# Four blocks abreast in the count products of the third layer's choice

**Trace summary.** How to read it: one execution, slowest core, us unless ns; L and a number is a source line. 1 busy time by engine, 2 the same in 40 slices (tenths; PEclk the granted TensorE clock), 3 DMA queues, 4 the chain that set the end, 5 groups by cost and what they waited for, 6 DMA issues and landing times. The chain is left out here.

```text
span 2348.1 us, 46445 instructions
## 1 busy us (share of the span) xinstructions
PE 2048.3 (87%) x18109; PEld 1382.5 (59%) x18109; DVE 1367.4 (58%) x3552; ACT 1046.0 (45%) x2492; POOL 606.8 (26%) x718
## 2 busy tenths in 40 slices
PE   4989999977779999699847777927999999999898
PEld 2556666656666677455545545625666666666565
DVE  2027777734455555466467774134966767776677
ACT  4225655632244444222343336324666666666322
POOL 3016920011110000105660005062333333333100
PEclk9989999987869999799955559956999999999999
DMA  2044020021010000511240013120000000000000
GB/s 64 18 30 21 2 38 2 2 56 17 12 53 1 1 1 1 171 34 30 34 128 2 2 40 105 37 78 24 1 1 1 1 1 1 2 1 2 5 15 18
DMA packets 110631, 61.89 MB, mean 26 GB/s; under 512 B 65576, under 2 KB 105040, under 8 KB 109264
## 3 DMA queue, kind: packets, MB, share of 16 engines
q1 hardware_dynamic: 102016, 50.14, 9.4%
q0 software_dynamic: 7680, 8.40, 1.9%
q10 hardware_dynamic: 720, 0.40, 0.1%
HBM read 37.41 MB, written 21.50 MB: 25 GB/s over the span
## 5 line engine op out<-in xcount | busy, mean ns | idle before, releaser
L2988 ACT ACTIVATE l_prob<-l_ps,l_neg_max 128x128 f32<-128x128 f32 (+1 forms) x512 | 208.7, 420 | 49.0 <-DVE l_neg_max L3089 44.4
L1628 ACT ACTIVATE l0a_prob<-l0a_pst 128x1024 f32<-128x1024 f32 x128 | 131.1, 1025 | 119.8 <-PE l0a_pst L1546 119.8
L2873 POOL TENSOR_TENSOR l_prob<-l_prob,l_total 128x256 f32<-128x256 f32 x128 | 78.6, 614 | 374.2 <-DVE l_total L3097 374.2
L1679 DVE TENSOR_REDUCE l0a_peak<-l0a_ps 128x4 f32<-128x1024 f32 x128 | 156.3, 1222 | 15.9 <-PE l0a_ps L1541 13.9
L1541 PE MATMUL l0a_ps<-l0a_k,l0a_q 32*128 32x256 f32 x1024 | 146.5, 406 | 3.0 <-ACT l0a_prob L1628 2.5
L3085 DVE TENSOR_TENSOR l_ps<-l_ps,future 128x512 f32<-128x512 f32 x128 | 89.4, 698 | 98.9 <-PE l_ps L2919 98.7
L1546 PE MATMUL l0a_pst<-l0a_q,l0a_k 32*128 32x256 f32 x1024 | 145.8, 400 | 0.2 <-ACT l0a_prob L1628 0.2
L651 ACT ACTIVATE l0e_hidden<-l0e_ph,l0f_b 128x512 f32<-128x512 f32 x128 | 88.0, 687 | 129.1 <-PE l0e_ph L562 129.0
L572 PEld LDWEIGHTS l0e_py<-l0f_w,l0e_hidden 128*128 128x128 f32 x1024 | 119.7, 192 | 35.0 <-ACT l0e_hidden L651 32.8
L2874 POOL TENSOR_TENSOR l_prob<-l_prob,l_total 128x512 f32<-128x512 f32 x128 | 133.2, 1041 | 0.0
L572 PE MATMUL l0e_py<-l0f_w,l0e_hidden 128*128 128x128 f32 x1024 | 129.8, 280 | 0.3 <-ACT l0e_hidden L651 0.3
(11 more groups left out here) (515 smaller groups left out, 4837.1 us busy)
## 6 DMA issues: line engine op xcount, KB each, us to landing
l_band<-zero SPq DMA_DIRECT2D x16, 272.0 KB, 6.8
x_tok<-in_x_dram SPq DMA_DIRECT2D x2, 2048.0 KB, 8.0
l2f_w<-in_L_ffn_w_dram SPq DMA_DIRECT2D x2, 2048.0 KB, 9.9
l_rows<-l_band SPq DMA_DIRECT2D x16, 256.0 KB, 3.7
l1f_w<-in_L_ffn_W_dram SPq DMA_DIRECT2D x3, 1024.0 KB, 11.8
gd_tri<-gp_tri SPq DMA_DIRECT2D x8, 256.0 KB, 2.0
l0f_w<-gd_tri SPq DMA_DIRECT2D x8, 256.0 KB, 12.8
gd_tri<-l0f_w SPq DMA_DIRECT2D x8, 256.0 KB, 8.6
```

The lines of the kernel that those rows point to most:

```text
L1628: act.activation(prob[:, (n // 2) % 2, pair, :, :].rearrange("p g t s -> p g (t s)"), pst[:, :, :, :].rearrange("p g t s -> p g (t s)"), A ...
L1679: dve.tensor_reduce(to, ps[m % 2][:, :, :, :], AX.X, ALU.max, negate=True).then_inc(max_ready, 1)
L2988: act.activation(prob[:, m % 4, h, cols], ps[m % 2][:, h, cols], ACT.Exp, bias=neg_max[:, m % 4, h, t:t + 1], accum_out=total[:, m % 4, h, ...
```

**Old kernel.**

- time, median of 3 runs: 2342.69 us (2342.02 to 2349.36)
- the profiled execution's own time: 2351.07 us
- its span in the trace: 2348.1 us
- TensorE busy over the span: 2048.3 us (87%)
- VectorE busy over the span: 1367.4 us (58%)
- ScalarE busy over the span: 1046.0 us (45%)
- GpSimd busy over the span: 606.8 us (26%)
- mean granted clock of TensorE: 0.9

**Task.**

```python
def balanced_assignment(scores):
    T, E = scores.shape
    C = T // E
    taken = jnp.zeros((T,), dtype=bool)
    parts = []
    for e in range(E):
        s = jnp.where(taken, -jnp.inf, scores[:, e])
        _, idx = jax.lax.top_k(s, C)
        parts.append(idx)
        taken = taken.at[idx].set(True)
    return jnp.concatenate(parts)
```

```python
local_proj = (x_pad @ w2)[:, idx]
q = inputs @ w1
score = jnp.squeeze(jnp.tanh(local_proj + q[:, :, None, :]) @ v, -1)
weight = jax.nn.softmax(score, axis=-1)
output = jnp.einsum('btk,btkh->bth', weight, local)
```

**Patch.** Every count product streams four neighbouring blocks of the comparison, 60 columns, in place of one block's 15. The sums go to 60 columns of PSUM, and only the first 15 are read, as before; those are the same sums, since the first 15 columns of the operand are block b. For the last three blocks the comparison's tile has three blocks more, set to zero once at the stage's start. The number of products, the comparison's work and what VectorE reads stay.

```diff
+    ABREAST = 4
...
-        reached = mem.sb("l2c_reached", [P, BLK, T], BF16)
+        reached = mem.sb("l2c_reached", [P, BLK + ABREAST - 1, T], BF16)
...
                         for b in range(BLK):
-                            ins = pe.matmul(p_count[:, 0:T], ones16[:, :], reached[:, b, :], start=(b == 0), stop=(b == BLK - 1))
+                            abreast = reached[:, b:b + ABREAST, :].rearrange("p b t -> p (b t)")
+                            ins = pe.matmul(p_count[:, 0:ABREAST * T], ones16[:, :], abreast, start=(b == 0), stop=(b == BLK - 1))
...
+                pool.memset(reached[:, BLK:, :], 0.0).then_inc(set_, 1)
...
-                    dve.wait_ge(set_, 6 + ROUNDS)
+                    dve.wait_ge(set_, 7 + ROUNDS)
...
-                        dve.tensor_tensor(reached[:, :, :], mine.unsqueeze(2).to_broadcast(wide), thr[:, 0:T].unsqueeze(1).to_broadcast(wide),
+                        dve.tensor_tensor(reached[:, 0:BLK, :], mine.unsqueeze(2).to_broadcast(wide), thr[:, 0:T].unsqueeze(1).to_broadcast(wide),
```

**Forecast.** VectorE and TensorE passing the choice back and forth were taken to bound the stage; 0.8 x 13 us gained less 0.2 x 27 us lost left about 5 us net gain, so 2338 us, range 2326 to 2355.

**After the run.** New time over old: 1.0031, so close to no change.

The change made the kernel slower: 2350.44 us median (2345.8 to 2359.22, 14 runs) against 2343.26 us (2339.65 to 2349.36, 14 runs), ratio 1.0031 with a 95% interval of 1.002 to 1.0041. The time lies within the range given, and on the side that was not forecast.

The account below looks back on a forecast made before the run.

Parts of the forecast that it names:

- the side that was not forecast: Whole kernel: slower than before, given a chance of 0.27, against 0.44 for faster and 0.29 for within 0.3%.
- what the faster clock gives back: VectorE's 26 waits for counts: at 0.32 us each they leave 8.3 of 21.7 us, 13 us gained with all lifted.
- What bounds the stage: 1250 to 1390 us: VectorE and TensorE alternate; VectorE is busy some 80%, its idle time nearly all waiting for counts.
- The price of the columns: Count products: 60 columns cost 0.73 us more per round at 1.2 GHz, at most 31 us in 42 rounds; nothing at 2.4 GHz.
- The assumption of one column per cycle: Count products on TensorE: 60 columns take 50 ns at 1.2 GHz and 25 ns at 2.4 GHz.
- The prediction's loss of 27 us: Count rounds at 1.2 GHz: of at most 31 us more in 42 rounds, VectorE would see some 27.
- How long the clock would stay up: TensorE in the stage: denser products lift the clock to 2.4 GHz for most of it, taken as 80%.
- the strongest way to the other side: TensorE's clock lifts, gaps follow, it falls half the time: 13.5 us lost against 6.5 gained, about 2350 us.

**Why the prediction was wrong.**

The main cause: where TensorE's clock stood at 1.2 GHz, a round of 32 count products of 60 columns took 1.78 us in place of 1.02 us, and VectorE waited for it. VectorE's waits for these counts rose from 21.7 to 34.9 us in the profiled executions, and the median from 2343.26 to 2350.44 us.

The step of the prediction that failed is what the faster clock gives back. The prediction (2338 us, range 2326 to 2355) had the clock up for 80% of the stage and took the gain in proportion to that share, 0.8 x 13 = 10.4 us less waiting, against 5.4 us lost. The clock was up for 52% of the stage, and these waits shrank by 1.4 us and grew by 14.4 us.

The rounds of both kernels do the same in the same order, so their waits can be set side by side:

| rounds of 42 | change of VectorE's wait, us |
|---|---|
| 19 longer by 0.53 to 0.90 | +13.8 |
| 20 longer by 0.11 at most, or the same | +0.6 |
| 3 shorter, by 0.37 to 0.51 | -1.4 |
| sum | +13.1 (21.7 to 34.9, but for rounding) |

In all 19 the clock stood at 1.2 GHz for the whole of the count products (16 rounds) or for most of them (three, at 0.58 to 0.61).

Point by point:

- **What bounds the stage: right.** VectorE and TensorE pass the search back and forth, and VectorE's own work is fixed (122 to 124 us in all kernels, before, after and the four experiments). The time of the stage followed the waits.
- **The price of the columns: right.** Expected were 0.73 us more a round at 1.2 GHz and nothing at 2.4 GHz; measured were 0.76 us and 0.10 us (1.07 against 0.97). The assumption of one column per cycle held (50 ns for 60 columns at 1.2 GHz). The prediction's loss of 27 us for a clock that stays down, taken for the 48% of the time in which it was down, is 13 us; 14.4 us were measured. With two blocks, 30 columns, the price vanished even at 1.2 GHz, 1.03 us a round, and the kernel took 0.9998 of the time before (0.999 to 1.0007).
- **How long the clock would stay up: too much.** I took 80% of the stage. It was up for 52% of the time, and for the whole of the count products in 22 of 42 rounds. I also left out that it was up 18% of the time already. At 60 columns the rounds at the higher level end sooner, VectorE does not, and the clock came down again between them; with the gaps filled by products that no result uses it stayed up for 76% of the time (0.88).
- **What the clock gives back: the term that failed.** I put it at 13 us with the clock up throughout, by giving each of VectorE's 26 waits for counts the 0.32 us of one wait at 2.4 GHz, which I called one of the same kind as the long ones. It was not: it is a short wait, and most of its kind last 0.37 or 0.38 us at 1.2 GHz too. Of the 26 waits 19 were short before (0.32 to 0.52 us), because most of a round stands under VectorE's own next sum; in the changed kernel such a wait takes 0.42 to 0.57 us with the clock up. Seven were long, 13.9 us of the 21.7. They come where projections and score products stand ahead of the counts on TensorE, so they shorten in full only if the clock is up for all of these. In the changed kernel the clock was at 1.2 GHz for most of what stood ahead of all seven, and rose between 0.8 us before and 1.4 us after the first count product. They still held 14.6 us. The first fence is such a round of the changed kernel, where the clock rose at 1303.3 us (wait 1.48 us, 1.99 us before); the second is one of the kernel with the gaps filled, with the clock up throughout:

```profile
1301.57 1.20 PE L2435 MATMUL l_pp<-xn_ch,l_w 128*128 128x256 f32 x2
1302.57 0.98 PE L2436 MATMUL l_pp<-xn_ch,l_w 128*128 128x256 f32 x2
1303.47 0.64 PE L2442 MATMUL l_ps<-l_tanh,l_v_place 128*32 128x256 f32 x8
...
1305.16 0.17 DVE L2686 TENSOR_SCALAR_CACHE_REDUCE l2c_over<-l2c_count 128x15 f32<-128x15 f32 x1 [1.48 <-PE l2c_count L2496]
```

```profile
1337.57 0.68 PE L2437 MATMUL l_pp<-xn_ch,l_w 128*128 128x256 f32 x2
...
1340.29 0.17 DVE L2691 TENSOR_SCALAR_CACHE_REDUCE l2c_over<-l2c_count 128x15 f32<-128x15 f32 x1 [0.78 <-PE l2c_count L2498]
```

- **The same with the gaps filled.** There the seven fell to 9.1 us, and the four of them with the clock up throughout to 0.64 to 0.78 us. An estimate from these rows: with the clock up for the whole stage, 60 columns would gain some 9 us, nearly all of it in the seven long waits, and not 13.
- **Where the clock did pay.** The prediction looked only at the waits for the threshold counts. VectorE also waits at the step that settles ties; that fell from 3.0 to 0.6 us, in the kernel before and the changed one (us, times, longest):

```profile
DVE l2c_need L2669 <- PE l2c_count L2501: 3.0, 5, 0.7
```

```profile
DVE l2c_need L2672 <- PE l2c_count L2503: 0.6, 1, 0.6
```

- **The sum, and some luck.** 5 us of gain were forecast, as 10.4 gained less 5.4 lost; the waits show 1.4 gained and 14.4 lost, and 2.4 us more gained at the tie steps. Together with one wait of 0.7 us for ScalarE that is gone, this is 10 us more, and from the first count product to the stage's end (the reduction that opens the placing of tokens, L2692 and L2695) the stage took 152.7 us before and 162.9 us after. What follows the stage took 1.8 us less in the profiled executions (945.4 and 943.6 us), and the medians lie 7.2 us apart; what gave back the 3 us is not shown. The case that I had named as the strongest way to the other side, the clock up half of the time, has the right cause and nearly the right time (2350 us), but its sum is 13.5 us lost against 6.5 gained. That its total is so close is in part luck.

That this is the cause, and not only a fitting sum, is shown by two kernels. With the count products left at 15 columns and six products of 240 columns put behind the counts' signal, the clock rose about as far (0.79) and the kernel took 0.9983 of the time before (0.9969 to 0.9996), with waits of 18.3 us. With the change and four such products to fill the gaps, the clock reached 0.88 and the ratio was 0.9983 (0.9973 to 0.9993), against 1.0031 for the change alone. And with eight blocks abreast the clock was up nearly always (0.91), but 32 products took 1.87 us even then, and one run took 2369.86 us.

The stage alone, first count product to the stage's end in the profiled executions, accounts for each kernel's time but for the 3 us of the change:

| kernel | granted clock | VectorE's waits for counts, us | stage, us | against before, us | medians against before, us | ratio of times |
|---|---|---|---|---|---|---|
| before | 0.59 | 21.7 | 152.7 | | | 1 |
| 30 columns | 0.59 | 21.2 | 153.0 | +0.3 | -0.3 | 0.9998 |
| 60 columns (the change) | 0.76 | 34.9 | 162.9 | +10.2 | +7.2 | 1.0031 |
| 60 columns, gaps filled | 0.88 | 21.5 | 149.9 | -2.8 | -2.8 | 0.9983 |
| 15 columns, the rest behind the signal | 0.79 | 18.3 | 149.5 | -3.3 | -3.3 | 0.9983 |
| 120 columns | 0.91 | 51.7 | 180.0 | +27.3 | +25.5 (one run, 2369.86 us) | |

What stays open: how much a clock at 2.4 GHz for the whole stage would give at 15 columns. No kernel here reached it. An estimate from the kernel with the columns behind the signal, where two long waits met a clock that was up throughout and took 0.69 and 0.55 us: about 9 us or 10 us in the seven long waits, and some 2 us in the others.

**What to carry to other kernels.**

Useless columns that are meant to lift TensorE's clock are paid on the path for as long as the clock has not risen: here 0.76 us in each such round. Put them behind the signal that another engine waits for; there the clock rose about as far (0.79), and the waits fell from 21.7 to 18.3 us. Before counting on a faster clock, look at which waits it shortens, and at what stands ahead of them: here, with 15 columns, most waits for the counts were 0.3 to 0.5 us at either level, only seven rounds of 42 had more than 0.4 us to give, and those gave it in full only where the clock was up for the work ahead of the counts too. And widen a small product first only as far as its own pace hides it (here 30 columns), then look whether the clock moved at all (here it did not).

**What the runs showed of the hardware.**

- A product's pace, worked out as (the time of 32 less the median duration of one at the same level) / 31: 15 columns 27 ns at 1.2 GHz and 26 ns at 2.4 GHz; 30 columns 27 ns at 1.2 GHz; 60 columns 50 ns at 1.2 GHz ((1780 - 235) / 31) and 28 ns at 2.4 GHz; 120 columns 53 ns at 2.4 GHz. The narrow products here have a floor that hardly depends on the clock, and the wide ones go by about one column per cycle. The Trainium skill, page "TensorE: Matmul & The Clock Gate", section "Wait — 56ns, not 53.3ns?", says both: start to start N / 1.2 GHz at the lower level, about 2.5 ns over N / 2.4 GHz at the higher, and never below about 25 ns. The trace agrees (50 ns for 50, 28 for 27.5, 53 for 52.5, and 26 for the floor).
- Records that show TensorE busy throughout can stand beside a clock at 1.2 GHz: from 1346 to 1350 us of the changed kernel TensorE was busy for 4.00 of 4.00 us at 0.50, as it was in the kernel before from 1298 to 1300 us (2.00 of 2.00 us at 0.50). Over the choice the granted clock was 0.59 at 15 and at 30 columns, 0.76 at 60 and 0.91 at 120, at busy times of 115.72 of 153 us, 117.80 of 154, 117.38 of 164 and 133.21 of 181.
